# Filler products in TensorE's pauses, and another order of the batches in the rows' columns

### What is the reference?

```python
x = x + L0_conv(ln(x))    # linear attention: softmax of q and k, context, out, layernorm
t = t + L0_ffn(ln(t))     # STU: causal convolution over 256 tokens
x = x + L1_conv(ln(x))    # the triangle:
...
a = sigmoid((x @ Wa1 + ba1) * (x @ Wa2 + ba2))
b = sigmoid((x @ Wb1 + bb1) * (x @ Wb2 + bb2))
g = sigmoid(x @ Wg + bg)
z = einsum('bikc,bkjc->bijc', a, b)
return g * (_ln(z, ln2_g, ln2_b) @ Wz + bz)
...
t = t + L1_ffn(ln(t))     # batchnorm, then an RNN over the tokens
x = x + L2_conv(ln(x))    # the first scan over rows:
...
def step(carry, row):
    new = row + relu(conv1d_same(carry, W))   # 9 taps along a row
    return (new, new)
...
t = t + L2_ffn(ln(t))     # 16 experts: logits, softmax, top 8 tokens, two layers
x = x + L3_conv(ln(x))    # the second scan over rows
t = t + L3_ffn(ln(t))     # batchnorm and RNN again
```

### Which lines change?

It adds calls of `keep_busy`, raises one from 2 to 6 products, and changes the order of the 32 batches in the columns of `xn` in form R: batch slot 4g + q becomes 8q + g, so that the eight batches of a quadrant q stand side by side. The writer of these columns (`ln_apply_r`) and the two readers that pick out a quadrant (`rows_back`, and the STU's adding back) follow; the operations and their sizes stay.

```diff
--- before.py
+++ after.py
@@ -36,7 +36,8 @@
 LN_CONV, LN_TOK = 1e-6, 1e-5
 
 
-BUSY = {2: 2, 3: 2, 4: 1, 5: 1, 7: 0}
+BUSY = {2: 2, 3: 6, 4: 1, 5: 1, 7: 0}
+BUSY_ATTN, BUSY_TRI, BUSY_SCAN, BUSY_LOGITS = 4, (3, 4, 6, 1), 3, 2
 BUSY_ROW, BUSY_START, BUSY_BACK = 1, 3, 1
 BUSY_EXPERTS = (4, 1, 2, 1, 4)
 WX_EARLY = [0, 2]
@@ -245,7 +246,7 @@
                 last.then_inc(S("strips"), 1)
 
         def ln_apply_r(dve, q, i):
-            dve.tensor_tensor(xn[:, :].rearrange("p (n g q) -> p q g n", g=G, q=NQ)[:, q], by_batch(bank[:, q, :]),
+            dve.tensor_tensor(xn[:, :].rearrange("p (n q g) -> p q g n", g=G, q=NQ)[:, q], by_batch(bank[:, q, :]),
                               by_batch(rs[:, i % 2, :]), ALU.mult).then_inc(S("ln_applied"), 1)
 
         def ln_square(act, i):
@@ -537,6 +538,7 @@
             pe.wait_ge(S("w_attn_in"), 16)
             pe.wait_ge(S("ln_logged"), CH)
             full(bank[:, 6, 0:P], wv_t, wo_bd).then_inc(S("wvo_ps"), 1)
+            keep_busy(BUSY_ATTN, 5)
 
             def attn_proj(u):
                 j, q = divmod(u, NQ)
@@ -657,7 +659,9 @@
             keep_busy(BUSY[3], 6)
             pe.wait_ge(S("x_stu"), CH)
             ln_centre(pe, CH * LN_TRI + CH - 1, tokens(xQ, CH - 1))
+            keep_busy(1, 6)
             ln_spread(pe, CH * LN_TRI + CH - 1)
+            keep_busy(BUSY_TRI[0], 6)
             pe.wait_ge(S("w_late_in"), 16)
             pe.wait_ge(S("ln_applied"), 4 * CH)
             for k in range(2):
@@ -672,6 +676,7 @@
                 last = full(bank[:, j, :], wg, flat(xm, j))
             last.then_inc(S("gate_ps"), 1)
             pe.wait_ge(S("b_pre"), 1)
+            keep_busy(BUSY_TRI[1], 6)
             pe.wait_ge(S("a_bd"), 2)
             pe.wait_ge(S("b_s"), 1)
             pe.wait_ge(S("b_zero"), 1)
@@ -689,12 +694,14 @@
                 last = pe.transpose(bank[:, 4 + m // 4, (m % 4) * P:(m % 4 + 1) * P], z_cols[:, m * P:(m + 1) * P], ident)
             last.then_inc(S("z_ps"), 1)
             full(bank[:, 6, 0:1], wz_rows, b2).then_inc(S("bz_ps"), 1)
+            keep_busy(BUSY_TRI[2], 7)
             pe.wait_ge(S("z_n"), 1)
             pe.wait_ge(S("bz2"), 1)
             for m in range(8):
                 last = pe.transpose(bank[:, 6 + m // 4, (m % 4) * P:(m % 4 + 1) * P], zn[:, m * P:(m + 1) * P],
                                     ident)
             last.then_inc(S("z_tr"), 1)
+            keep_busy(BUSY_TRI[3], 4)
             pe.wait_ge(S("z_t"), 1)
             pe.wait_ge(S("wz_g"), 1)
             pe.wait_ge(S("gate"), 1)
@@ -763,13 +770,14 @@
                     ln_pe_r(pe, k, xsQ, lambda: pe.wait_ge(S("x_rnn0"), 1))
                 else:
                     ln_pe_r(pe, k, xQ, lambda: pe.wait_ge(S("x_moe"), CH))
+                keep_busy(BUSY_SCAN, 4)
 
 
                 def rows_back(j, rs_):
                     for r in rs_:
                         for q in range(NQ):
                             last = full(bank[C * q:C * q + C, j, r * P:(r + 1) * P], ident[:, C * r:C * r + C],
-                                        carry[:, 4 * j:4 * j + 4, 1:5, q:B:NQ])
+                                        carry[:, 4 * j:4 * j + 4, 1:5, G * q:G * q + G])
                     if rs_[-1] == NQ - 1:
                         last.then_inc(S("back_ps"), 1)
 
@@ -803,6 +811,8 @@
                 ln_spread(pe, CH * (k + 1) + 3)
                 if i == 1:
                     wx(1, k + 1, 1)
+                else:
+                    keep_busy(BUSY_LOGITS, 4)
 
             def experts():
                 pe.wait_ge(S("ln_applied"), CH * 7)
@@ -1152,7 +1162,7 @@
                 for q in range(NQ):
                     for r in range(NQ):
                         xs = back(j, q, r)
-                        last = dve.tensor_tensor(xs, stu[C * r:C * r + C, :, q:B:NQ].rearrange("p t g -> p g t"), xs,
+                        last = dve.tensor_tensor(xs, stu[C * r:C * r + C, :, G * q:G * q + G].rearrange("p t g -> p g t"), xs,
                                                  ALU.add)
                 last.then_inc(S("x_stu"), 1)
```

### Where does the old version spend its time?

How to read it: one execution, slowest core, us unless ns; L and a number is a source line. 1 busy time by engine, 2 the same in 40 slices (tenths; PEclk the granted TensorE clock), 3 DMA queues, 4 the chain that set the end, 5 groups by cost and what they waited for, 6 DMA issues and landing times.

```text
span 517.6 us, 6298 instructions
## 1 busy us (share of the span) xinstructions
PE 454.7 (88%) x2426; PEld 289.8 (56%) x2426; DVE 264.7 (51%) x566; ACT 180.2 (35%) x362; POOL 32.6 (6%) x32
## 2 busy tenths in 40 slices
PE   7699999998889999998957649998798899799991
PEld 2266777764255577644627446493464574465491
DVE  3499877786778040033043544646333637423645
ACT  1675766653540001011002633464313410403260
POOL 0135111111000000000000000000000000000000
PEclk8899999998999999999987977998899899899997
DMA  8300000079910000000020000000000000000002
GB/s 284 128 1 2 1 0 1 1 164 203 205 39 1 1 0 1 0 0 0 1 41 0 1 1 2 0 1 2 0 2 1 0 1 0 0 2 1 1 0 83
DMA packets 6506, 15.20 MB, mean 29 GB/s; under 512 B 2619, under 2 KB 5323, under 8 KB 5707
## 3 DMA queue, kind: packets, MB, share of 16 engines
q1 hardware_dynamic: 5899, 14.25, 11.3%
q10 hardware_dynamic: 576, 0.52, 0.3%
HBM read 5.86 MB, written 1.05 MB: 13 GB/s over the span
## 4 chain that ended last, share of the span: by engine, by line
PE 68%; DVE 18%; ACT 8%; issue 4%; DMA 1%; POOLq 0%; SPq 0%; DVEq 0%; ACTq 0%
PE bank L509 23%; PE bank L620 18%; PE bank L783 5%; PE bank L202 5%; PE bank L729 3%; PE bank L196 3%; PE bank L740 3%; DVE xQ L1155 2%; ACT lnv L261 2%; PE bank L218 2%; ACT rs L266 2%; PE bank L576 1%; ACT sq L255 1%; DVE attn_scratch L1119 1%; DVE xn L248 1%
## 5 line engine op out<-in xcount | busy, mean ns | idle before, releaser
L620 PE MATMUL bank<-xn,arena 128*128 128x512 f32 (+15 forms) x332 | 88.9, 427 | 2.4 <-DVE xn L248 2.4
L620 PEld LDWEIGHTS bank<-xn,arena 128*128 128x128 f32 x332 | 56.3, 190 | 36.0 <-issue 27.0
L255 ACT ACTIVATE sq<-bank 128x512 f32<-128x512 f32 x36 | 21.3, 591 | 125.4 <-PE bank L196 105.0
L202 PE MATMUL bank<-sq,sb_consts 128*128 128x512 f32 x72 | 40.0, 638 | 1.6 <-ACT sq L255 0.7
L1155 DVE TENSOR_TENSOR xQ<-bank,xQ 32x128 f32<-32x128 f32 x64 | 24.4, 381 | 33.1 <-PE bank L654 18.0
L783 PEld LDWEIGHTS bank<-arena,sb_w_late 128*128 128x128 f32 x180 | 25.3, 208 | 18.8 <-DVE arena L1306 7.1
L261 ACT ACTIVATE lnv<-bank 128x512 f32<-128x512 f32 x36 | 21.5, 597 | 40.6 <-PE bank L202 40.6
L783 PE MATMUL bank<-arena,sb_w_late 128*128 128x128 f32 x180 | 29.9, 307 | 6.4 <-DVE arena L1306 5.5
L509 PE MATMUL bank<-xn,sb_w_attn 128*128 128x512 f32 x64 | 32.4, 624 | 3.5 <-ACT wvo L892 3.3
L509 PE MATMUL bank<-sb_consts 128*128 128x512 f32 (+1 forms) x78 | 35.1, 565 | 0.0
L196 PE MATMUL bank<-xQ,sb_consts 128*128 128x512 f32 x40 | 22.1, 645 | 9.0 <-DVE xQ L1155 6.7
(11 more groups left out here) (191 smaller groups left out, 709.6 us busy)
## 6 DMA issues: line engine op xcount, KB each, us to landing
arena<-arena SPq DMA_DIRECT2D x4, 1024.0 KB, 16.2
arena<-in_w_spec SPq DMA_DIRECT2D x2, 1024.0 KB, 9.4
arena<-arena SPq DMA_DIRECT2D x4, 512.0 KB, 8.2
sb_w_late<-in_w_late SPq DMA_DIRECT2D x1, 1100.5 KB, 12.5
xR<-in_x SPq DMA_DIRECT2D x4, 256.0 KB, 4.4
arena<-arena SPq DMA_DIRECT2D x4, 256.0 KB, 4.3
sb_w_attn<-in_w_attn SPq DMA_DIRECT2D x1, 641.0 KB, 6.6
arena<-arena SPq DMA_DIRECT2D x4, 128.0 KB, 2.5
```

The lines of the kernel that those rows point to most:

```text
L202: pe.matmul(bank[:, var_bank(i), :], mean32, sq[:, i % 2, :], start=True, stop=True)\
L255: act.activation(sq[:, i % 2, :], bank[:, i % CH, :], ACT.Square).then_inc(S("ln_squared"), 1)
L620: return mm(bank[:, k, lo * B:hi * B], lhs, cols[:, at * B:(at + hi - lo) * B], start=start, stop=stop, **kw)
```

### What were the times without the change?

| what | value |
|---|---|
| median of three runs | 520.04 us |
| the profiled execution | 519.54 us, span 517.6 us |
| busy, share of the span: TensorE (PE), VectorE (DVE), ScalarE (ACT) | 88%, 51%, 35% |
| granted TensorE clock, mean of the span | 0.944 |
| chain that ended last, by engine | PE 68%, DVE 18%, ACT 8%, issue 4% |
| ahead of the attention: PE idle, then the first four instructions of 512 columns | 3.31 us, then 3.19 us |
| ahead of the last centring before the triangle: PE idle | 4.66 us |
| ahead of the triangle's 128 output instructions: PE idle, then they take | 1.11 us, then 5.63 us |
| ahead of a scan's first row: PE idle, both scans | 2.73 us |
| the first three rows of the first scan, start to start | 2.03, 1.97, 1.31 us |
| a row with 16 `rows_back` instructions behind it, start to start; those 16 alone | 1.89 us; 1.03 us |

### Did it help?

Run time went down by 3.6%.

The changed kernel takes 501.5 us (median of four runs, 500.5 to 504.33), the kernel before 520.63 us (median of four, 518.61 to 522.08). The ratio is 0.9644, 95% interval 0.9592 to 0.9696. The profiled execution of the changed kernel has a span of 498.7 us, against 517.6 us.

The account below looks back on a forecast made before the run. A chain of waits between TensorE and the other two engines sets the end, with TensorE often at half clock after pauses. 520 less 10 (fillers) less 8 (order) gives 502 us, range 496 to 511.

Parts of the forecast that it names:

- the fillers fit into the pauses: TensorE's pauses: fillers of about 0.86 us each nearly fit, e.g. three (2.6 us) in 2.76, six (5.2) in 6.67.
- The four ahead of the attention: Fillers before the attention: the only ones expected to overrun their pause, and only slightly.
- the eight places: Stretches behind filled pauses, from the attention's start to the logits: at full clock, 13.4 us gained in all.
- the attention's start: Start of the attention, behind added fillers: 1.1 us gained at full clock.
- the step ahead of the projections: Last mean and variance before the triangle: 1.5 us gained at full clock; the spread took 2.07 us, elsewhere about 1.0.
- the output products: The triangle's output products: 2.1 of 5.63 us gained at full clock.
- the scans' starts: First rows of both scans, with three fillers in each scan's 2.73 us pause: 2.6 us gained at full clock.
- the discount from 13.4 to 10 us: Filler gains cut because some pauses keep rests up to 1.5 us and the clock may still fall in a few.
- The logits' term: Experts' logits, behind two fillers (1.7 us) in a 2.08 us pause: 1.7 of 3.54 us gained at full clock.
- The term for the order of the batches: Products carrying rows back in the scans: contiguous reading saves 4 us a scan, 8 in all.
- Two readings behind the term: Scans: contiguous products run 47 in a microsecond, like the contraction's; VectorE's answer binds a row's step at about 1.4 us.
- The way to slower: Fillers at half clock take 1.7 us each, overrun by 2 to 4 us at eight places, about 529 us; slower 0.02.

Follow-up runs that it names:

- run 47: Not a run label: part of "run 47 in a microsecond", the forecast's count for the contraction's products; by their lengths, 34 in a microsecond.

### Why was the prediction right, and where it was off?

The main cause of the gain is that TensorE no longer falls to half clock around the pauses that are now filled with products that nobody reads (fillers). The changed kernel takes 501.5 us and the one with the new order but no added filler 513.87 us, so the fillers are worth 12.4 us, two thirds of the gain; with the same fillers only 8 columns wide the kernel took 513.68 us, so it is their streaming that does it. In the triangle, in the stretch from 264 to 324 us of either trace, the granted clock was 0.70 to 0.87 in five stretches of 12 us before, and 1.00 in all five after. In both kernels TensorE waits there for the same results of VectorE and ScalarE; the fillers only change at which clock it goes on. Where nothing was added the clock still fell, to a mean of 0.63 from 120 to 124 us, 0.57 from 346 to 350 us and 0.57 from 407 to 415 us. The Trainium skill ("TensorE: Matmul & The Clock Gate", section "What's actually happening") says that a gate passes the clock according to how busy TensorE has been recently; the kernel with narrow fillers agrees, with 5.44 us for the contraction where full fillers gave 3.77.

The second cause is the order of the batches. With the fillers alone the kernel took 509.19 us, so the order is worth another 7.7 us, and the trace puts it at 7.35: 2.7 us in the rows and 0.9 at the end of each of two scans. The 32 products that carry rows back at the end of a scan took 1.94 us where they read every fourth float32, and 1.01 us where the eight batches are contiguous, both at clock 1.00.

The forecast was 502 us, in a range of 496 to 511. Point by point:

- That the fillers fit into the pauses was right. The four ahead of the attention, which were expected to overrun slightly, did not delay it (3.77 us from the product ahead of them to the first product of the attention before, 3.78 after).
- The gains of the eight places came out at 13.1 us where the sum said 13.4: the attention's start 1.2 for 1.1 forecast, the step ahead of the projections 1.4 for 1.5, the projections 1.8 for 1.6, the contraction 1.65 for 1.8, the transposes 0.9 for 1.0, the output products 1.9 for 2.1, the scans' starts 2.7 for 2.6, the logits 1.6 for 1.7.
- The step that failed is the discount from 13.4 to 10 us, "the clock may still fall in a few; I count 10". In the trace none of the eight places fell, in spite of rests of up to 1.34 us in the pauses; the 3.4 us set aside for them was zero. In its place the expert stage took 17.82 us instead of 16.32, a loss of 1.5 us that the forecast did not have. The two errors partly cancelled, so that the total came within 1 us of the forecast is in part luck.
- That loss does not come with the fillers. The same stretch took 17.93 us with the new order and no filler, 16.25 us with the fillers and the old order, and 16.28 us with both and only the two fillers ahead of the logits left out; it has a short form of 16.3 us and a long one of 17.8 to 18.1. The long form came in neither of two traces with the old order and in four of five with another one, and whether the order has a part in that stays open. The same section of that page of the Trainium skill says that the gate watches in windows that run free of the kernel, so that the moment of a change of clock differs from run to run; that fits the two forms, but no run here shows the windows.
- The logits' term is not secured. Without the two fillers ahead of them, the logits ran at full clock after a pause of 2.07 us, and the kernel took 501.64 us. The trace of before, with a pause of 2.08, had them at half clock (3.54 us), and so had, nearly, those with the new order alone (3.25 us behind 2.07) and with narrow fillers (3.32 us behind 1.73). So that pause costs 1.6 us in some executions only, and these two fillers show no gain that the runs can measure.
- The term for the order of the batches was 8 us and came out at 7.35. A row with 16 products behind it that carry rows back steps in 1.44 us where "about 1.4" was said, and these 16 take 0.57 us where 0.45 was expected. Two readings behind the term were wrong. The contraction does not run 47 in a microsecond; that counts every instruction running in it, and 128 of them take 3.77 us, 34 in a microsecond. The contiguous row products run at that rate: in both, groups of four begin 0.11 us apart. Four groups make 0.44 us; the rest of the 0.57 lies at the change to and from the row's own products, and the forecast had nothing for it. And it is not VectorE's answer that binds such a row: the chain that ended last goes on TensorE from the row (0.87 us) to the 16 (0.57 us) and to the next row, while rows without such products, where VectorE binds, step in 1.25 to 1.32 us.
- The way to slower, fillers that run at half clock and overrun their pauses, did not come about: in the changed kernel the twelve filler instructions behind the STU took 5.31 us, 0.44 us each, which is full clock.

The two parts do not add up in the medians: with the fillers alone and with the order alone the kernel took 10.2 and 5.5 us less than before, which makes 15.7, where the ratio of the changed kernel gives 18.5. The intervals of the two ratios, times 519.4 us (7.0 to 11.6 and 3.6 to 7.1 us), leave room for that. In the profiled executions they do add up: their spans are 13.8 and 5.5 us shorter than that of before, 19.3 us against 18.9. The profiled execution with the fillers alone is the fastest of its four, 505.62 us at a mean granted clock of 0.981; the other three took 508.88 to 510.82 us at 0.971 to 0.975. The slower ones go with a lower clock, and at which place it fell in them stays open.

### What carries over to other kernels?

Read a pause of TensorE together with the length of the instructions behind it: where the same shape takes 5.4 us in one place and could take 3.8, the pause costs more than its own length. Here products that filled the pauses but for rests of up to 1.34 us gave that back and delayed nothing. Size each filler block by its own pause, and give it wide products; as many narrow ones gave nothing. Lay an array that TensorE reads as its streamed operand so that neighbours in the order of reading are neighbours in memory; in this kernel every second float32 was nearly as good, every fourth was not. Check it by comparing how long as many instructions of the same shape take, and not by the count of instructions in a short window: overlapping ones are counted at both of its ends, and the count of the contraction, 47, stood for a rate of 34.

### What did the runs show that was not expected?

Reading every second float32 is nearly free for the streamed operand, every fourth is not: 32 products of 128 columns took 1.01, 1.10 and 1.94 us at distances of one, two and four elements. The Trainium skill ("SBUF — State Buffer", section "Specifications (TRN2)") states lines of 16 bytes that need at least two hits each for full bandwidth; at two elements a line is hit twice, at four once, and the three times agree with that, but for the 9% between the first two.

The clock can fall while TensorE is never idle. In the expert stage of the changed kernel it was 0.57 from 407 to 415 us, with TensorE busy for all 8 us and for the 4 us ahead of them. It fell among 32 instructions with 33 rows and 32 columns each, which took 4.77 us where they took 3.75 in the traces with the short form:

```profile
405.27 4.77 PE L510 MATMUL bank<-arena 33*128 33x32 f32 x32
409.97 2.07 PE L510 MATMUL bank<-sb_consts 128*128 128x512 f32 x2
411.97 1.92 PE L510 MATMUL bank<-arena 128*32 128x32 f32 x32
```

The filler behind them took 2.07 us for its two instructions, twice its length at full clock. A high busy share is then no sign of a high clock; only the clock's own column tells.

The same stretch of a kernel can run at either clock, from one execution to the next. Behind a pause of 2.40 us at the start of the STU, which none of the kernels changes, the clock fell in one of seven traces and cost 3.0 us (184 instructions in 50.97 us for 47.97). At the end of the attention it fell in five of the seven and cost 0.9 us: the time from TensorE's start behind a pause of about 2 us there to the next centring product was 6.87 us in the changed kernel and 5.96 us with the fillers and the old order. A difference of 1 to 3 us between two single traces is then not yet one between two kernels.
